# The first transfers of a cross-attention and mixture-of-experts kernel in another order, one of them cut in four

## The chip, the cores and the metric

The kernel runs on one core of a Trainium2 chip. A core has five engines with a sequencer each: TensorE (PE in the profile, with PEld for its weight loads), VectorE (DVE), ScalarE (ACT), GpSimd (POOL) and SyncE (SP), which in this kernel issues every transfer between HBM and the on-chip memory. The metric is the device time of one execution, in microseconds (us); less is better.

## The reference, cut to what matters

```python
x = x + xattn(layernorm(x), ctx, ctx, pos, mask, Wq, Wk, Wv, Wo)   # 8 x 128 tokens of 512; 32 heads, 8 key/value heads of 128
x = x + ffn(layernorm(x), ...)                                      # router, 16 experts (4 groups, 2 kept, top 2), 2 shared

def xattn(query, key, value, pos, mask, Wq, Wk, Wv, Wo):
    q, k, v = query @ Wq, key @ Wk, value @ Wv       # split into heads
    q, k = rope(q, cos[pos], sin[pos]), rope(k, cos[pos], sin[pos])
    scores = where(mask == 0, -1e9, q @ k.T / sqrt(128))
    return (softmax(scores) @ v) @ Wo                # each key/value head serves 4 query heads
```

Everything is float32. The queries come from the layer-normalised x, the keys and values from ctx, which is not normalised.

## The kernel before, in words

The 1,024 tokens are 8 tiles of 128, in two halves of 4 tiles. One group g of 8 holds one key/value head and its 4 query heads; `attend(g)` runs ten steps per group, in which projections of the next group's heads stand between the scores and products of this one's. After the 8 groups come the router and 18 experts. To keep float32 precision, each operand is split in a rounded part ("hi") and a remainder ("lo"), and each product is three matmuls (L433 to L435).

The change concerns the prologue, ahead of `attend(0)`. There is no scheduler: each engine's program is written out by hand, in one function per engine, and engines wait for each other by semaphores. All transfers are issued by SP (L379 on), one behind the other on one queue.

The prologue does two things with the data that arrives first.

- **x, first half** (`sb_acc`, L382): DVE takes mean and variance of 4 tiles (`tile_stats`, L1005 and L1007), casts the positions to float (L1119), works out the inverse standard deviation in a chain of small operations (`invert_std`, L347 to L356), normalises the 4 tiles (`normalise`, L1013), and PE transposes them (`turn_tile`, L482). ACT rounds each transposed tile (`turn_hi`, L688) and DVE takes the remainder (`turn_lo`, L1019).
- **ctx, first half** (`ctx_raw`, a part of the buffer `sb_q_t`, L387): PE transposes 4 tiles with the identity `ident` (L386), ACT and DVE split them in the same way. There is no work of DVE ahead of the transposes.

The order on DVE is fixed: statistics of x, positions, inverse deviation, normalised tiles, one position one-hot, then the remainders of the 4 ctx tiles, then those of the 4 x tiles:

```python
dve.wait_ge(x_loaded[0], 16)
for b in range(TPH):
    tile_stats(b, b)
...
normalise(0, 1)
...
for b in range(TPH):
    turn_lo(b, ctx_hi[:, :, tile_cols(b)], ctx_lo[:, :, tile_cols(b)])
for b in range(TPH):
    turn_lo(TPH + b, act_hi[:, :, tile_cols(b)], act_lo[:, :, tile_cols(b)])
```

PE begins with the 4 ctx tiles, for which it waits for the whole first half of ctx, and goes on to the 4 x tiles. Tile b of x goes into the same PSUM bank as tile b of ctx, so its transposes wait for two things: that the tile is normalised, and that DVE has taken the remainder of ctx tile b out of the bank (`turned_split`). ACT's first work is the cast of the table of cosines and sines (L813), for which it waits for the transfer `rope` (L385). GpSimd (POOL) takes the remainder of that table and makes three one-hots of positions. PE looks up cosines and sines with these (`cos_sin`, L591 and L592), and projects the first heads; later in the prologue the second halves of x and ctx go through the same steps.

Of the kernel before, what the change touches and what calls it, by code (L numbers as in the profile page):

```python
# [35 lines left out]
TPH = B // 2  # L36
# [79 lines left out]
def build(nc, x, ctx_in, pos, mask, wq, wkv, wo, rw, rb, rbias, w12, w3, b3, rope, iota, ident_in, out):  # L116
# [4 lines left out]
    with ExitStack() as stack:  # L121
        def sb(name, shape, dt=F32):
            return stack.enter_context(nc.sbuf_tensor(f"sb_{name}", shape, dt))

        def sem(name):
            return stack.enter_context(nc.semaphore(f"s_{name}"))
# [36 lines left out]
        ident = sb("ident", [P, P])  # L163
# [15 lines left out]
        ctx_raw = q_t[:, :, HALF:T]  # L179
        ctx_raw2 = wo_raw  # L180
# [33 lines left out]
        ties = r3.rearrange("p b (i k) -> p b i k", i=RG)  # L214

        x_loaded = [sem(f"x_loaded{h}") for h in range(2)]
        ctx_loaded = [sem(f"ctx_loaded{h}") for h in range(2)]
        pos_loaded = sem("pos_loaded")
        mask_loaded = sem("mask_loaded")
        consts_loaded = sem("consts_loaded")  # L220
# [81 lines left out]
        def tile_cols(b):  # L302
            return slice(b * P, (b + 1) * P)
# [3 lines left out]
        def turn_bank(n):  # L307

            if n < 2 * B:
                return bank[4 + n % 4]  # L310
            return bank[(0, 1, 2, 3, 0, 1, 4, 5)[n - 2 * B]]

        def split_before(n):

            return n if n < STAGED[0] else n - len(STAGED)

        def ew_slot(e):

            return 2 if isinstance(e, int) and e == 1 else 0

        def ew3_raw(e):

            first = (E + 2) * at_start(e, 1)
            return ew3_both[:, first:first + E + 2]
# [54 lines left out]
        @block.sync  # L379
        def _(sp):  # L380
            halves = [slice(0, TPH), slice(TPH, B)]
            sp.dma_start(acc[:, halves[0], :], x[:, halves[0], :]).then_inc(x_loaded[0], 16)  # L382
            sp.dma_start(pos_i, pos).then_inc(pos_loaded, 16)
            sp.dma_start(iota_t[:], iota).then_inc(pos_loaded, 16)
            sp.dma_start(rope_tab, rope).then_inc(rope_loaded, 16)  # L385
            sp.dma_start(ident[:], ident_in).then_inc(consts_loaded, 16)  # L386
            sp.dma_start(ctx_raw, ctx_in[:, halves[0], :]).then_inc(ctx_loaded[0], 16)  # L387
            sp.dma_start(wkv_raw[:], wkv[0]).then_inc(wqkv_loaded, 16)
            sp.dma_start(wq_raw[:], wq[0]).then_inc(wq0_loaded, 16)
            sp.dma_start(mask_i, mask).then_inc(mask_loaded, 16)  # L390
            sp.dma_start(acc[:, halves[1], :], x[:, halves[1], :]).then_inc(x_loaded[1], 16)
            sp.dma_start(ctx_raw2[:], ctx_in[:, halves[1], :]).then_inc(ctx_loaded[1], 16)

            sp.wait_ge(turned, 3 * TPH)
            sp.dma_start(wo_raw[:], wo[0]).then_inc(wo_loaded, 16)
            with sp.Fori(1, G) as g:

                sp.wait_ge(wqkv_split, g * NW)
                sp.dma_start(wq_raw[:], wq[bass.ds(g, 1)].rearrange("a p j c n -> p (a j) c n")).then_inc(wqkv_loaded, 16)
                sp.dma_start(wkv_raw[:], wkv[bass.ds(g, 1)].rearrange("a p j c n -> p (a j) c n")).then_inc(wqkv_loaded, 16)  # L400
                sp.wait_ge(wo_split, g * J)
                sp.dma_start(wo_raw[:], wo[bass.ds(g, 1)].rearrange("a p j n -> p (a j) n")).then_inc(wo_loaded, 16)

            sp.wait_ge(wqkv_split, G * NW)
            sp.dma_start(rw_sb, rw).then_inc(router_loaded, 16)
            sp.dma_start(rb_sb, rb).then_inc(router_loaded, 16)
            sp.dma_start(rbias_sb, rbias).then_inc(router_loaded, 16)
            for e in range(2):
                sp.dma_start(ew_raw[:, ew_slot(e):ew_slot(e) + 2], w12[e]).then_inc((ew0_loaded, ew_loaded)[e], 16)
            sp.wait_ge(wo_split, G * J)  # L410
            for e in range(2):
                sp.dma_start(ew3_raw(e), w3[e]).then_inc((ew30_loaded, ew3_loaded)[e], 16)
            sp.wait_ge(b3_cleared, 1)
            for i in range(3):
                sp.dma_start(b3_raw[i * BLOCK:i * BLOCK + NE + 1, :], b3).then_inc(b3_loaded, 16)
            with sp.Fori(2, NX) as e:
                sp.wait_ge(ew_split, e * 2)
                sp.dma_start(ew_raw[:, 0:2], w12[bass.ds(e, 1)].rearrange("a p j c n -> p (a j) c n")).then_inc(ew_loaded, 16)

                sp.wait_ge(ew3_split, e)  # L420
                sp.wait_ge(h_done, e * 2)
                sp.dma_start(ew3_raw(e), w3[bass.ds(e, 1)].rearrange("a p n -> p (a n)")).then_inc(ew3_loaded, 16)
            for b in range(B):

                sp.wait_ge(y_added, (NX - 1) * B + b + 1)
                sp.dma_start(out[:, b, :], acc[:, b, :]).then_inc(stored, 16)
            sp.wait_ge(stored, B * 16)

        @block.tensor
        def _(pe):  # L430
# [34 lines left out]
            def turn_tile(src, n):  # L465

                if n == 2 * B + TPH - 1:
                    pe.wait_ge(scores_capped, G * B)
                if n - 2 * B in (4, 5):
                    pe.wait_ge(h_done, 1)  # L470
                if n - 2 * B in (6, 7):

                    pe.wait_ge(y_added, n - 2 * B - 5)

                earlier_tile = n - TPH
                if n in range(TPH, 2 * B):
                    if earlier_tile in STAGED:
                        pe.wait_ge(staged, earlier_tile - STAGED[0] + 1)
                    else:
                        pe.wait_ge(turned_split, split_before(earlier_tile) + 1)  # L480
                for c in range(C):
                    ins = pe.transpose(turn_bank(n)[:, tile_cols(c)], src[:, c * P:(c + 1) * P], ident[:, :])  # L482
                ins.then_inc(turned, 1)
# [98 lines left out]
            def cos_sin(h):  # L582


                for c in range(PC):
                    n = h * PC + c
                    if n < HOTS_POOL:
                        pe.wait_ge(pool_hot_ready, n + 1)
                    else:
                        pe.wait_ge(hot_ready, n + 1 - HOTS_POOL)  # L590
                    pe.matmul(bank[2 + h][:, :], tab_lo[:, c, :], one_hot[n % 4], start=(c == 0), stop=False)  # L591
                    pe.matmul(bank[2 + h][:, :], tab_hi[:, c, :], one_hot[n % 4],  # L592
                              start=False, stop=(c == PC - 1)).then_inc(hot_used, 1)

            pe.wait_ge(consts_loaded, 16)
            pe.wait_ge(ctx_loaded[0], 16)
            for b in range(TPH):
                turn_tile(ctx_raw[:, b, :], b)
            for b in range(TPH):
                pe.wait_ge(normed_ready, b + 1)  # L600
# [5 lines left out]
            pe.wait_ge(turned_split, 2 * TPH)  # L606
            project(PROLOGUE_Q[0], -1)
            cos_sin(1)
            pe.wait_ge(ctx_loaded[1], 16)
            for b in range(TPH):  # L610
                turn_tile(ctx_raw2[:, b, :], STAGED[b])
            for n in PROLOGUE_Q[1:] + PROLOGUE_V[:1]:
# [692 lines left out]
```

## Time and profile before

| | |
|---|---|
| time, median of 3 runs | 949.88 us (949.62 to 952.02) |
| the profiled execution: span from the first to the last instruction | 947.9 us |
| median time less that span | 1.98 us |
| busy, share of the span | PE 96%, DVE 71%, ACT 36%, POOL 32% |
| end of the prologue: first matmul of the scores (L540) | 55.47 us |
| mean TensorE clock granted | 0.992 of full speed |

The profiled execution has no time of its own beside its span; the runs that are timed are others. All times of the rows are in us from the start of the span. A wait is the idle time of an engine ahead of an instruction, put down to what released it last. In the chain of waits, each piece is what the next one waited for, followed back from the last instruction. The tile names are those of the buffers, so `sb_q_t<-ctx_in` is the load of the first half of ctx, and `sb_v_t<-rope` that of the table. In the stretches, PEclk is the TensorE clock granted, as a share of full speed (1.00 is 2.4 GHz, 0.50 is 1.2 GHz).

### The profile page before, as it was taken

What the parts mean: (1) busy time and instruction counts of PE and PEld (TensorE: products, weight loads), DVE (VectorE), ACT (ScalarE), POOL (GpSimd) and SP (SyncE); (2) the same over time, 40 slices, a digit from 0 to 9 for tenths busy, and PEclk for the clock granted to TensorE, in tenths of its full rate; (3) what the DMA queues carried; (4) which work ended last, traced back from release to release, by engine and by line L of the source; (5) the groups of instructions that cost most, each with busy time, mean ns of one, the idle gap of its engine ahead of it and who ended that gap; (6) DMA issues with size and microseconds to landing.
All of it is one profiled execution on the core that took longest, in us unless ns stands there. A gap on an engine that the chain in (4) does not pass through costs nothing.

```text
span 947.9 us, 12956 instructions
## 1 busy us (share of the span) xinstructions
PE 906.1 (96%) x4400; PEld 756.2 (80%) x4400; DVE 676.5 (71%) x1071; ACT 338.7 (36%) x911; POOL 299.7 (32%) x291
## 2 busy tenths in 40 slices
PE   3889999999999999999999999989999999999998
PEld 3678888888888888888888888767778888888886
DVE  6898868868869869869878868865765454645455
ACT  3444434334434433424425424542342222222221
POOL 3653343334324325225325324241113131222221
PEclk9999999999999999999999999999999999999999
DMA  7210100101011011011011010000111121111112
GB/s 302 112 45 1 67 23 24 50 17 44 13 54 44 0 66 44 0 66 44 0 66 44 0 46 23 1 27 1 33 36 64 33 66 33 51 48 44 55 44 89
DMA packets 11979, 43.25 MB, mean 46 GB/s; under 512 B 1795, under 2 KB 1923, under 8 KB 9526
## 3 DMA queue, kind: packets, MB, share of 16 engines
q1 hardware_dynamic: 11958, 42.97, 12.8%
q8 instruction: 13, 0.21, 0.1%
q14 instruction: 8, 0.07, 0.0%
HBM read 40.87 MB, written 2.10 MB: 45 GB/s over the span
## 4 chain that ended last, share of the span: by engine, by line
PE 76%; DVE 17%; ACT 3%; issue 2%; DMA 1%; POOL 0%; DVEq 0%; ACTq 0%; POOLq 0%
PE bank_ps L433 23%; PE bank_ps L435 23%; PE bank_ps L434 22%; PE bank_ps L540 3%; PE bank_ps L548 2%; ACT sb_probs L781 2%; DVE sb_rope_b L1042 2%; DVE sb_rope_b L1041 2%; DVE sb_probs L1071 2%; DVE sb_rope_a L1040 2%; DVE sb_capped L1050 2%; DVE sb_q_t L1013 1%; DVE sb_neg_max L1055 1%; PE bank_ps L482 1%; DVE sb_stats L1005 1%
## 5 line engine op out<-in xcount | busy, mean ns | idle before, releaser
L433 PE MATMUL bank_ps<-sb_act_hi,sb_wq_lo 128*128 128x512 f32 x544 | 216.9, 399 | 5.3 <-DVE sb_rope_b L1042 4.2
L435 PE MATMUL bank_ps<-sb_act_hi,sb_wq_hi 128*128 128x512 f32 x544 | 212.8, 391 | 0.0
L434 PE MATMUL bank_ps<-sb_act_lo,sb_wq_hi 128*128 128x512 f32 x544 | 212.4, 390 | 0.0
L878 POOL TENSOR_TENSOR sb_wq_lo<-sb_wq_raw,sb_wq_hi 128x512 fp32r<-128x512 f32 x68 | 87.5, 1298 | 297.9 <-ACT sb_wq_hi L741 196.0
L781 ACT ACTIVATE sb_probs<-sb_capped,sb_neg_max 128x128 f32<-128x128 f32 x256 | 100.4, 393 | 94.4 <-DVE sb_neg_max L1055 94.4
L433 PEld LDWEIGHTS bank_ps<-sb_act_hi,sb_wq_lo 128*128 128x128 f32 x544 | 102.5, 188 | 27.0 <-DVE sb_rope_b L1042 4.7
L911 POOL TENSOR_TENSOR sb_q_t<-sb_rope_a,sb_rope_b 128x512 f32<-128x512 f32 x64 | 82.4, 1287 | 121.3 <-DVE sb_rope_b L1042 121.3
L435 PEld LDWEIGHTS bank_ps<-sb_act_hi,sb_wq_hi 128*128 128x128 f32 x544 | 102.4, 188 | 22.3
L434 PEld LDWEIGHTS bank_ps<-sb_act_lo,sb_wq_hi 128*128 128x128 f32 x544 | 102.7, 189 | 20.3
L1098 DVE SCALAR_TENSOR_TENSOR sb_rope_b<-bank_ps,sb_wo_raw,sb_rope_a 128x512 f32<-128x512 f32 x36 | 27.0, 750 | 115.2 <-PE bank_ps L435 114.5
L433 PE MATMUL bank_ps<-sb_wo_hi,sb_o_lo 128*128 128x512 f32 x256 | 101.5, 397 | 2.2 <-DVE sb_o_lo L1083 2.2
L1111 DVE SCALAR_TENSOR_TENSOR sb_acc<-bank_ps,sb_wkv_raw,sb_acc 128x512 f32<-128x512 f32 x144 | 98.6, 744 | 1.9 <-PE bank_ps L435 1.0
L435 PE MATMUL bank_ps<-sb_wo_hi,sb_o_hi 128*128 128x512 f32 x256 | 99.8, 390 | 0.0
L434 PE MATMUL bank_ps<-sb_wo_lo,sb_o_hi 128*128 128x512 f32 x256 | 99.7, 390 | 0.0
L789 ACT CAST sb_o_hi<-bank_ps 128x512 fp32r<-128x512 f32 x64 | 37.7, 588 | 116.0 <-PE bank_ps L435 116.0
L774 ACT CAST sb_probs_hi<-bank_ps 128x512 fp32r<-128x512 f32 x64 | 37.7, 589 | 97.5 <-PE bank_ps L548 97.5
L540 PEld LDWEIGHTS bank_ps<-sb_k_t,sb_q_t 128*128 128x128 f32 x512 | 66.6, 192 | 4.4
L1071 DVE TENSOR_TENSOR sb_probs<-sb_probs,sb_row_inv 128x512 f32<-128x512 f32 x64 | 66.9, 1045 | 2.2
L540 PE MATMUL bank_ps<-sb_k_t,sb_q_t 128*128 128x128 f32 x512 | 67.5, 275 | 0.0
L878 POOL TENSOR_TENSOR sb_wo_lo<-sb_wo_raw,sb_wo_hi 128x512 fp32r<-128x512 f32 x32 | 42.3, 1350 | 72.1 <-ACT sb_wo_hi L718 72.1
L763 ACT CAST sb_ctx_hi<-sb_rope_b 128x512 fp32r<-128x512 f32 x36 | 22.5, 625 | 107.5 <-DVE sb_rope_b L1098 107.5
L433 PEld LDWEIGHTS bank_ps<-sb_wo_hi,sb_o_lo 128*128 128x128 f32 x256 | 48.1, 188 | 12.5 <-DVE sb_o_lo L1083 2.9
(153 smaller groups left out, 1621.3 us busy)
## 6 DMA issues: line engine op xcount, KB each, us to landing
sb_wq_raw<-w SPq DMA_DIRECT2D x18, 512.0 KB, 3.3
sb_wq_raw<-wq SPq DMA_DIRECT2D x8, 1024.0 KB, 4.8
sb_wo_raw<-wo SPq DMA_DIRECT2D x8, 1024.0 KB, 4.8
sb_wo_raw<-w SPq DMA_DIRECT2D x18, 257.0 KB, 2.6
sb_wkv_raw<-wkv SPq DMA_DIRECT2D x8, 512.0 KB, 5.5
sb_acc<-x SPq DMA_DIRECT2D x2, 1024.0 KB, 9.1
out<-sb_acc SPq DMA_DIRECT2D x8, 256.0 KB, 2.0
sb_q_t<-ctx_in SPq DMA_DIRECT2D x1, 1024.0 KB, 7.5
```

The lines of the kernel that those rows point to most:

```text
L433: pe.matmul(out_ap, st_lo, mv_hi, start=first, stop=False)
L434: pe.matmul(out_ap, st_hi, mv_lo, start=False, stop=False)
L435: return pe.matmul(out_ap, st_hi, mv_hi, start=False, stop=last)
L540: ins = pe.matmul(bank[2 + s % 2][:, tile_cols(j)], q_t[:, j, tile_cols(s)], k_t[:, tile_cols(s)], start=True, stop=True)
L774: nc.scalar.copy(probs_hi[:, :], bank[4][:, :]).then_inc(probs_hi_done, 1)
L781: ins = nc.scalar.activation(probs[:, s % 2, j, :], capped[:, s % 2, j, :], ACT.Exp, bias=neg_max[:, s % 2, j:j + 1], scale=1.0, accum_out ...
L789: nc.scalar.copy(o_hi[:, :, :], bank[5][:, :].rearrange("p (j t) -> p j t", j=J)).then_inc(o_hi_done, 1)
L878: return nc.gpsimd.tensor_tensor(dst, raw, hi.bitcast(F32), ALU.subtract)
L911: nc.gpsimd.tensor_tensor(dst, rope_a[:, part, :], rope_b[:, part, :], ALU.add).then_inc(roped, 1)
L1071: nc.vector.tensor_tensor(probs[:, s % 2, :, :], probs[:, s % 2, :, :], row_inv[:, s % 2, :].unsqueeze(2).to_broadcast([P, J, P]), ALU.mul ...
L1098: nc.vector.scalar_tensor_tensor(out=h_t[:, h, :], in0=inner_bank(e, h, 1)[:, :], scalar=ew3_raw(e)[:, E + 1:E + 2], in1=silu_t[:, h, :], ...
L1111: nc.vector.scalar_tensor_tensor(out=acc[:, b, :], in0=bank[4 + b % 4][:, :], scalar=gates[:, b, bass.ds(e, 1)], in1=acc[:, b, :], op0=ALU ...
```

## The change

The identity (64 KB) and the first half of ctx (1,024 KB) are issued ahead of the first half of x (1,024 KB), the positions (512 KB), the index column (2 KB) and the rope table (256 KB). The first half of ctx is issued as 4 transfers of 256 KB, one for each tile, each with a semaphore of its own, and PE waits for each tile ahead of its transposes and no longer for the whole. The other transfers keep their order. The semaphore of the second half of ctx has another name.

```diff
@@ -214,7 +214,8 @@
-        ctx_loaded = [sem(f"ctx_loaded{h}") for h in range(2)]
+        ctx_tile_loaded = [sem(f"ctx_tile_loaded{b}") for b in range(TPH)]
+        ctx2_loaded = sem("ctx2_loaded")
@@ -379,17 +380,18 @@
             halves = [slice(0, TPH), slice(TPH, B)]
+            sp.dma_start(ident[:], ident_in).then_inc(consts_loaded, 16)
+            for b in range(TPH):
+                sp.dma_start(ctx_raw[:, b, :], ctx_in[:, b, :]).then_inc(ctx_tile_loaded[b], 16)
             sp.dma_start(acc[:, halves[0], :], x[:, halves[0], :]).then_inc(x_loaded[0], 16)
             sp.dma_start(pos_i, pos).then_inc(pos_loaded, 16)
             sp.dma_start(iota_t[:], iota).then_inc(pos_loaded, 16)
             sp.dma_start(rope_tab, rope).then_inc(rope_loaded, 16)
-            sp.dma_start(ident[:], ident_in).then_inc(consts_loaded, 16)
-            sp.dma_start(ctx_raw, ctx_in[:, halves[0], :]).then_inc(ctx_loaded[0], 16)
             sp.dma_start(wkv_raw[:], wkv[0]).then_inc(wqkv_loaded, 16)
...
-            sp.dma_start(ctx_raw2[:], ctx_in[:, halves[1], :]).then_inc(ctx_loaded[1], 16)
+            sp.dma_start(ctx_raw2[:], ctx_in[:, halves[1], :]).then_inc(ctx2_loaded, 16)
@@ -593,8 +595,8 @@
             pe.wait_ge(consts_loaded, 16)
-            pe.wait_ge(ctx_loaded[0], 16)
             for b in range(TPH):
+                pe.wait_ge(ctx_tile_loaded[b], 16)
                 turn_tile(ctx_raw[:, b, :], b)
@@ -606,7 +608,7 @@
-            pe.wait_ge(ctx_loaded[1], 16)
+            pe.wait_ge(ctx2_loaded, 16)
```

The queue of SP at the start of the program, before. The two-number shapes are partitions x elements; `sb_acc<-x` is the first half of x.

```order
L382 DMA sb_acc<-x 128x2048
L383 DMA sb_capped<-pos 128x1024
L384 DMA sb_iota_t<-iota 128x4
L385 DMA sb_v_t<-rope 128x512
L386 DMA sb_ident<-ident 128x128
L387 DMA sb_q_t<-ctx_in 128x4x512
L388 DMA sb_wkv_raw<-wkv 128x1024
L389 DMA sb_wq_raw<-wq 128x2048
```

And the same place after the change.

```order
L383 DMA sb_ident<-ident 128x128
L385 DMA sb_q_t<-ctx_in 128x512 x4
L386 DMA sb_acc<-x 128x2048
L387 DMA sb_capped<-pos 128x1024
L388 DMA sb_iota_t<-iota 128x4
L389 DMA sb_v_t<-rope 128x512
L390 DMA sb_wkv_raw<-wkv 128x1024
L391 DMA sb_wq_raw<-wq 128x2048
```

The load of x has moved from the first place to the sixth: five transfers now stand ahead of it. From the weights on (`sb_wkv_raw<-wkv`) the order is as it was.

The first instructions of PE before; L482 is the transpose of `turn_tile`, four to a tile, and the waits are those of the instruction in whose row they stand.

```order
L482 MATMUL bank_ps<-sb_ident,sb_q_t 128x128 [waits s_ctx_loaded0,s_consts_loaded]
L482 MATMUL bank_ps<-sb_ident,sb_q_t 128x128 x15
L482 MATMUL bank_ps<-sb_ident,sb_q_t 128x128 [waits s_turned_split,s_normed_ready]
L482 MATMUL bank_ps<-sb_ident,sb_q_t 128x128 x3
L482 MATMUL bank_ps<-sb_ident,sb_q_t 128x128 [waits s_turned_split,s_normed_ready]
```

And after the change (the line numbers are two higher).

```order
L484 MATMUL bank_ps<-sb_ident,sb_q_t 128x128 [waits s_ctx_tile_loaded0,s_consts_loaded]
L484 MATMUL bank_ps<-sb_ident,sb_q_t 128x128 x3
L484 MATMUL bank_ps<-sb_ident,sb_q_t 128x128 [waits s_ctx_tile_loaded1]
L484 MATMUL bank_ps<-sb_ident,sb_q_t 128x128 x3
L484 MATMUL bank_ps<-sb_ident,sb_q_t 128x128 [waits s_ctx_tile_loaded2]
L484 MATMUL bank_ps<-sb_ident,sb_q_t 128x128 x3
L484 MATMUL bank_ps<-sb_ident,sb_q_t 128x128 [waits s_ctx_tile_loaded3]
L484 MATMUL bank_ps<-sb_ident,sb_q_t 128x128 x3
L484 MATMUL bank_ps<-sb_ident,sb_q_t 128x128 [waits s_turned_split,s_normed_ready]
```

The 16 transposes of ctx are the same; three waits have come in between them. The transposes of x behind them wait for the same two semaphores as before. No other engine's instructions move.

## Rows read from the trace of the kernel before

**Rows 1.** Chain of waits, first 62 us: start us, length us, what.

```profile
0.73 5.33 DMA sb_acc<-x
...
17.69 0.61 DVE sb_ctx_lo L1019
18.44 3.48 PE bank_ps L482 x16
...
42.50 0.79 PE bank_ps L433
...
52.15 2.68 PE bank_ps L482 x12
```

**Rows 2.** Waits of PE, first 56 us: us in total, times, longest us.

```profile
PE bank_ps L482 <- DMA sb_q_t<-ctx_in: 11.1, 1, 11.1
PE bank_ps L433 <- DVE sb_rope_b L1042: 4.2, 1, 4.2
PE bank_ps L482 <- DVE sb_ctx_lo L1019: 3.7, 1, 3.7
```

**Rows 3.** Waits of DVE, first 56 us.

```profile
DVE sb_stats L1005 <- DMA sb_acc<-x: 6.1, 1, 6.1
DVE sb_rope_a L1040 <- PE bank_ps L435: 2.4, 1, 2.4
```

**Rows 4.** Transfers issued, to landing: count, KB, us (rw from the whole run).

```profile
sb_acc<-x SPq DMA_DIRECT2D x1, 1024.0 KB, 5.3
sb_v_t<-rope SPq DMA_DIRECT2D x1, 256.0 KB, 6.0
...
sb_q_t<-ctx_in SPq DMA_DIRECT2D x1, 1024.0 KB, 7.5
...
sb_ident<-ident SPq DMA_DIRECT2D x1, 64.0 KB, 5.5
...
sb_wkv_raw<-rw SPq DMA_DIRECT2D x1, 32.0 KB, 1.7
```

**Rows 5.** Instructions of SP in order of time: start us, us.

```profile
0.73 0.40 SPq L382 DMA_DIRECT2D sb_acc<-x  x1
...
2.84 0.65 SPq L386 DMA_DIRECT2D sb_ident<-ident  x1
3.53 0.45 SPq L387 DMA_DIRECT2D sb_q_t<-ctx_in  x1
```

**Rows 6.** Stretches: length, busy us (x) by engine, PEclk, DMA share, GB/s.

```profile
1.50:3.50 2.00, 0.00 (x0) 0.00 (x0) 0.00 (x0) 0.51 (x1) 0.00 (x0) 1.00 0.86 225
3.50:5.00 1.50, 0.00 (x0) 0.00 (x0) 0.00 (x0) 0.00 (x0) 0.00 (x0) 1.00 0.95 388
5.00:8.00 3.00, 0.00 (x0) 0.00 (x0) 1.85 (x5) 0.00 (x0) 0.00 (x0) 1.00 1.01 371
8.00:11.00 3.00, 0.00 (x0) 0.00 (x0) 2.86 (x8) 0.62 (x1) 1.51 (x2) 1.00 1.07 414
...
42.50:45.50 3.00, 3.00 (x7) 2.42 (x8) 2.05 (x3) 0.00 (x0) 2.97 (x3) 0.50 0.19 78
...
52.30:55.70 3.40, 3.40 (x18) 3.40 (x18) 3.37 (x7) 1.76 (x3) 0.00 (x0) 0.51 0.00 0
```

**Rows 7.** Instructions in order of time: start us, us, engine, what, idle before.

```profile
8.14 0.62 ACT L813 CAST sb_wkv_hi<-sb_v_t 128x512 fp32r<-128x512 f32 x1 [6.13 <-DMA sb_v_t<-rope]
...
11.13 3.65 PE L482 MATMUL bank_ps<-sb_ident,sb_q_t 128*128 128x128 f32 x16 [11.13 <-DMA sb_q_t<-ctx_in]
...
35.11 1.16 DVE L350 TENSOR_SCALAR sb_rstd<-sb_var_eps 128x4 int32<-128x4 int32 x1
...
36.19 1.30 POOL L878 TENSOR_TENSOR sb_wkv_lo<-sb_wkv_raw,sb_wkv_hi 128x512 fp32r<-128x512 f32 x1
...
37.55 1.20 DVE L353 TENSOR_TENSOR sb_tmp<-sb_rstd 128x4 f32<-128x4 f32 x1
...
38.78 0.16 DVE L354 TENSOR_TENSOR sb_tmp<-sb_tmp,sb_minus_half 128x4 f32<-128x4 f32 x1
```

## The prediction

> **What bounds the kernel now.** I read the page's busy shares first. PE is busy 96% of the span, so over most of the program only PE's own work counts; the change touches none of it after 31 us. What is left is the prologue, up to the first scores at 55.47 us: whatever moves that point moves the end, because behind it PE hardly waits.
>
> Next I read the waits of PE in the prologue [rows 2]. The longest by far is for the first half of ctx, 11.1 us. It invites the reading that an earlier ctx saves time. But a wait is worth something only if nothing else ends at the same place. Behind the 16 transposes of ctx (11.13 to 14.78 us [rows 7]) PE waits again, 3.7 us, for DVE's remainder of ctx tile 0 [rows 2]. So the transposes could have come 3.7 us later without loss.
>
> Then the chain of waits [rows 1] and DVE's own waits [rows 3]. The chain begins with the transfer of x (0.73 us, 5.33 long), goes through DVE's work on x to the first remainder of ctx (17.69), then to PE's transposes of x (18.44). DVE waits 6.1 us for x, and after that only for PE, 2.4 us, at a place where PE had itself waited 4.2 us for DVE [rows 2, 3]. From the landing of x to the scores there is thus no slack on DVE that would swallow a later start. Of all waits of the first 62 us three name a transfer: PE for ctx, DVE for x, and ACT for the rope table (6.13 us, to 8.14 [rows 7]). Only that for x is on the chain.
>
> **The change part by part.** *ctx and identity earlier.* Bytes on the queue: 64 KB (0.066 MB) and one tile (0.262 MB). At the 225 GB/s of the first stretch [rows 6] the tile's 0.328 MB are through 1.5 us after the data begin, at 3.0. x had its 1.049 MB through at 5.0 to 5.1 and landed at 0.73 + 5.33 = 6.06 [rows 1], so I add 1.0 for the landing, and 0.2 for a gap (below): PE starts near 4.2 instead of 11.13. The other tiles come 0.262 / 0.388 = 0.7 us apart [rows 6], faster than PE turns one (3.65 / 4 = 0.91 [rows 7]). The batch ends near 7.9. Worth to the end: nothing. Its followers are ACT's rounding, which waits for ACT's own cast of the rope table, and DVE's remainders, which stand behind all of DVE's work on x. Of the 3.7 us wait on DVE it makes one of 3.7 + 3.2 + 6.9 = 13.8 us. The three added waits of PE have only the rest of this batch behind them, and cost nothing for the same reason.
>
> *x later.* Five transfers, 0.066 + 1.049 = 1.114 MB, now stand ahead of x. I work out when 1.049 MB and when 2.163 MB were through in the trace of before [rows 6]: 225 x 2.0 + 388 x 1.5 = 1.032 MB at 5.0 us, so x ended at 5.05; 371 x 3.0 = 1.113 more gives 2.145 at 8.0, so 2.163 ends at 8.05. Delay 3.0 us. This way the slow start of the queue (225 GB/s) is paid by ctx and no longer by x, once in either order. Low end: all of the 1.114 MB at the best rate of these stretches, 414 GB/s, is 2.7. High end: from the landing of rope (2.12 issued + 6.0 = 8.1) to that of ctx (3.53 + 7.5 = 11.0) [rows 4, 5] identity and ctx took 2.9; to it comes the issue of the identity, 3.53 - 2.84 = 0.69 us until the next can be issued [rows 5], which is not hidden while the queue is empty: 3.6. The identity's own bytes fill 0.066 / 0.225 = 0.3 of the 0.69, so up to 0.4 is a gap. I take half, 0.2, and get 3.2 us: x lands at 9.3. Cutting ctx in four costs three more issues of 0.46 us, under the 0.6 to 0.7 us for which one tile's data occupy the queue, so it starves nothing.
>
> The Trainium skill speaks against the cut: "DMA: Bandwidth & Descriptors", section "Rules for kernel authors", wants at least 1 MiB in one transfer for full bandwidth, and its "Anatomy of one DMA" gives each a fixed part of 2.0 us. If that part were paid in turn, five transfers would hold x back by an estimated 10 + 2.6 = 12.6 us. The trace bears that out only for a transfer alone: rope and identity, 256 and 64 KB, landed 0.3 us apart (8.1 and 2.84 + 5.5 = 8.3 [rows 4]).
>
> *rope, positions, index column later.* The positions follow x as before, and DVE uses them after 3.2 us of statistics. The rope table lands as much later as x, so ACT casts it near 11.3 (8.14 before). ACT then rounds four ctx tiles and one weight, five operations of the size of that cast (0.62 us), so it is done near 11.3 + 6 x 0.62 = 15.0; DVE takes the first remainder at 17.69 + 3.2 = 20.9. Covered by 5.9 us. If that cover went, each us more of ACT's lateness would be one more at the end.
>
> *Weights, mask, second halves.* The same bytes stand ahead of them. Three more issues make 1.4 us more of issuing, with the queue full until 20 us; none of them is waited for in the trace of before.
>
> *Sum.* DVE starts 3.2 us later, and everything of the prologue that hangs on it, PE's transposes of x (18.44 becomes 21.6) and the scores (55.47 becomes 58.7), moves by the same. Against the profiled execution: 947.9 + 3.2 = 951.1 us of span. The median of the runs stands 1.98 above that span, and with the same difference the time is 949.88 + 3.2 = 953.1 us.
>
> **The rivals.**
>
> *A, ctx was the bound.* PE starts 6.9 us earlier, and the end with it: 949.88 - 6.9 = 943.0. For it stands only the size of the wait; against it PE's second wait and DVE's place in the chain [rows 1, 2]. It is decided at one place: PE's transposes of x would have to start before 18.4 us, which needs DVE's remainder of ctx earlier than DVE has x normalised. DVE's order forbids that.
>
> *B, DVE's stall beside GpSimd goes.* Three small operations of DVE, 35.11 to 38.7 us, take 1.16 to 1.20 us each where the next takes 0.16 [rows 7], each ending with an operation of GpSimd (one of them at 36.19). If the shift put them beside no GpSimd work, about 3 x 1.0 = 3.1 us came back: 950.0, no change. For it: the rope table and GpSimd's weight splits follow other transfers than x. Against: at that place GpSimd itself waits for DVE's rotation, so both move together.
>
> *C, the clock.* TensorE runs at half clock (1.2 GHz) in 42.5 to 45.5 and in 52.3 to 55.7 [rows 6], both behind waits for DVE (4.2 us ahead of the first [rows 2]). Half of each is what it costs, 1.5 and 1.7 us. A shifted program may lose one of these or get one more: 953.1 - 1.6 = 951.5 or 954.7. The idle time ahead of both remains, so neither is likely. Beside this: the Trainium skill ("TensorE: Matmul & The Clock Gate", section "What's actually happening") says that the gate keeps a time of its own that the kernel's start does not reset, so that the same kernel draws a different number of slow matmuls. One trace can't show that; the 2.4 us between the runs of before would agree.
>
> *D, transfers serve one another in parallel.* If the queue worked on several at once, x would not wait for ctx: 949.9. Against it: landings come in the order of issue and at the pace of the bytes [rows 4, 6].
>
> *E, each transfer pays its own latency in turn.* The smallest alone took 1.7 us [rows 4]; five of them and the bytes make 8.5 + 2.7 = 11.2 us, 961.1. The 0.3 us between rope and identity speak against it. It is the skill's rule above, in the rows' numbers.
>
> **How the numbers follow.** A measurement of this kernel tells about 0.3% (2.85 us) from no change: faster below 947.0, slower above 952.7. My forecast, 953.1, has 0.67; its own range is 952.0 to 954.4 (2.7 and 3.6 us of delay, with 0.5 to 0.8 for the run). Four fifths of it lie above 952.7: 0.53 slower, 0.14 same. A has 0.04 (faster); B 0.08 (same, 0.01 of it faster); C 0.09 with a stretch lost (same) and 0.06 with one more (slower); D 0.04 (same); E 0.02 (slower). Together: faster 0.05, same 0.34, slower 0.61. The predicted time is 953.1. The range 951.3 to 954.9 takes in the forecast and both cases of C, and leaves out A, B, D and E, 0.18.
>
> **What would show it.** In the profile after: PE's first transpose near 4.2 us; DVE's first statistics near 9.3 (8.8 to 9.7); ACT's cast of the table near 11.3; PE's wait for the remainder of ctx near 13.8 us instead of 3.7, its transposes of x at 21.6; the first scores at 58.7. I am wrong if x lands before 8.5, if DVE has a new wait between x and the transposes, or if the scores come less than 2 us later though x does: then DVE had slack that these rows do not show.

## The result, and the profile after

| | before | after |
|---|---|---|
| time, median of 4 runs | 949.78 us (949.62 to 952.02) | 955.87 us (954.93 to 956.57) |
| ratio, with its 95% interval | | 1.0059 [1.0045, 1.0073] |
| span of the profiled execution | 947.9 us | 953.5 us |

The change makes the kernel slower, as forecast, but by 5.6 us of span (0.59%) and not by 3.2: 955.87 lies above the range of 951.3 to 954.9. Beside two later sets of runs (953.93 and 954.71 us, ratios 1.0044 and 1.0048) the first result is the high one of three. The later two medians lie inside the range, but that is the width of the range and not the forecast: x lands at 10.0 us there, outside the 8.8 to 9.7 that was named. The mean loss of the three is about 4.8 us, half as much again as forecast.

The chain of waits of the changed kernel, first 62 us (start us, length us, what), answers to [rows 1].

```profile
3.07 8.45 DMA sb_acc<-x
...
23.87 3.65 PE bank_ps L484 x16
...
48.13 0.80 PE bank_ps L435
```

x is still what the prologue hangs on. It is issued at 3.07 us and lands at 11.52, not at 6.06 (5.46 later). PE's transposes of x begin at 23.87 (18.44 before, 5.43 later), the projection at 48.13 (42.50, 5.63 later), the first scores at 61.07 (55.47, 5.60 later). The delay of x goes through to the scores.

The waits of the first 60 us (us in total, times, longest), against [rows 2, 3].

```profile
PE bank_ps L484 <- DVE sb_ctx_lo L1021: 13.9, 1, 13.9
...
ACT sb_wkv_hi L815 <- DMA sb_v_t<-rope: 11.6, 1, 11.6
DVE sb_stats L1007 <- DMA sb_acc<-x: 11.5, 1, 11.5
...
PE bank_ps L484 <- DMA sb_q_t<-ctx_in: 6.1, 2, 4.6
```

PE waits less for ctx (6.1 for 11.1 us) and 13.9 us for DVE, where it had waited 3.7: what it saved at the load it sits out one wait later. The 6.1 us are two waits, and the second is the first sign of what went beyond the forecast. Instructions of PE in order of time:

```profile
4.57 2.79 PE L484 MATMUL bank_ps<-sb_ident,sb_q_t 128*128 128x128 f32 x12 [4.57 <-DMA sb_q_t<-ctx_in]
8.90 1.11 PE L484 MATMUL bank_ps<-sb_ident,sb_q_t 128*128 128x128 f32 x4 [1.54 <-DMA sb_q_t<-ctx_in]
23.87 2.37 PE L484 MATMUL bank_ps<-sb_ident,sb_q_t 128*128 128x128 f32 x10 [13.86 <-DVE sb_ctx_lo L1021]
```

Three tiles of ctx came in time, the fourth at 8.9 us. The stretches of the changed kernel (columns as in [rows 6]; the last two numbers are the share of time in which the 16 DMA engines were busy, and GB/s):

```profile
1.50:3.50 2.00, 0.00 (x0) 0.00 (x0) 0.00 (x0) 0.51 (x1) 0.00 (x0) 1.00 0.66 175
3.50:5.00 1.50, 0.43 (x2) 0.46 (x3) 0.00 (x0) 0.00 (x0) 0.00 (x0) 1.00 0.91 309
5.00:8.00 3.00, 2.36 (x12) 1.91 (x10) 0.00 (x0) 0.00 (x0) 0.00 (x0) 1.00 0.90 315
8.00:11.00 3.00, 1.11 (x4) 0.71 (x4) 0.00 (x0) 0.00 (x0) 0.00 (x0) 1.00 0.98 388
```

By 8.0 us 0.350 + 0.464 + 0.945 = 1.76 MB had moved. The fourth ctx tile ends 1.11 MB down the queue and yet lands only at 8.9. So over 0.6 MB that stands behind it had moved before it was complete. Which part of it was late, these rows don't show. And x's last byte, 2.163 MB down, would by these rates be through at 8.0 + 0.40 / 0.388 = 9.0 us, 0.9 to 1.0 later than the 8.05 of the forecast; it lands 2.5 us behind that, where before the landing came 1.0 us behind the bytes. The excess over the forecast is thus two things here, a lower rate (0.9 to 1.0 us) and a later landing (1.5).

### The profile page after: what moved, and what is told of

The parts are those of the page before. It is cut to its first block, busy times and chain, and to the rows that moved or that the text cites. A ratio compares the mean times of both kernels' runs of the same rounds, so it can differ in the third digit from the quotient of the medians.

```text
span 953.5 us, 12959 instructions
## 1 busy us (share of the span) xinstructions
PE 906.8 (95%) x4400; PEld 756.6 (79%) x4400; DVE 676.3 (71%) x1071; ACT 337.3 (35%) x911; POOL 299.7 (31%) x291
## 4 chain that ended last, share of the span: by engine, by line
PE 76%; DVE 17%; ACT 3%; issue 2%; DMA 1%; POOL 1%; SPq 0%; DVEq 0%; ACTq 0%; POOLq 0%
PE bank_ps L435 23%; PE bank_ps L437 23%; PE bank_ps L436 23%; PE bank_ps L542 3%; PE bank_ps L550 2%; ACT sb_probs L783 2%; DVE sb_probs L1073 2%; DVE sb_rope_b L1044 2%; DVE sb_rope_b L1043 2%; DVE sb_rope_a L1042 1%; DVE sb_capped L1052 1%; DVE sb_q_t L1015 1%; DVE sb_neg_max L1057 1%; DVE sb_stats L1007 1%; DMA sb_acc<-x 1%
## 5 line engine op out<-in xcount | busy, mean ns | idle before, releaser
L437 PEld LDWEIGHTS bank_ps<-sb_act_hi,sb_wq_hi 128*128 128x128 f32 x544 | 102.5, 188 | 22.2
```

Source lines behind the costliest of these rows:

```text
L437: return pe.matmul(out_ap, st_hi, mv_hi, start=False, stop=last)
```

## The experiments

All compare with the kernel before on the same chip. The landing of x is read from a single profile each; the medians are over 5 to 11 runs. The kernel before had medians of 949.69 to 950.82 us beside them, so the ratios compare better than the times. In the code, lines without a change are left out at `...`.

**Order alone.** Theories: R, the excess comes from the 2 KB rows of ctx; C, from the cut in four.

```diff
+            sp.dma_start(ident[:], ident_in).then_inc(consts_loaded, 16)
+            sp.dma_start(ctx_raw, ctx_in[:, halves[0], :]).then_inc(ctx_loaded[0], 16)
             sp.dma_start(acc[:, halves[0], :], x[:, halves[0], :]).then_inc(x_loaded[0], 16)
...
-            sp.dma_start(ident[:], ident_in).then_inc(consts_loaded, 16)
-            sp.dma_start(ctx_raw, ctx_in[:, halves[0], :]).then_inc(ctx_loaded[0], 16)
```

> Identity and the first half of ctx ahead of x, ctx in one transfer of 1,024 KB as before the change (nothing cut). In the changed kernel x landed at 11.54 us, 5.5 later than before and 2.3 later than forecast. Theory R (rows): the 2.3 us come from ctx's 2 KB rows, which the just started queue serves slowly and unevenly over its DMA engines, cut or not: x lands at 11 to 12 us and the time is 955 to 956. Theory C (cut): the 2.3 us come from the four transfers with a completion each: without the cut x lands at 9.1 to 9.5 and the time is 952.9 to 953.3. Either way the time less that of the kernel before equals the delay of x's landing within 0.7 us.

Measured: 954.31 us, ratio 1.0040 [1.0027, 1.0054]. Its stretches, and DVE's first instruction:

```profile
1.50:3.50 2.00, 0.00 (x0) 0.00 (x0) 0.00 (x0) 0.50 (x1) 0.00 (x0) 1.00 0.58 153
3.50:5.00 1.50, 0.00 (x0) 0.00 (x0) 0.00 (x0) 0.00 (x0) 0.00 (x0) 1.00 0.97 371
5.00:8.00 3.00, 1.57 (x8) 1.60 (x9) 0.00 (x0) 0.00 (x0) 0.00 (x0) 1.00 1.06 438
...
21.80:27.20 5.40, 5.36 (x21) 5.00 (x22) 4.46 (x7) 2.86 (x5) 0.49 (x1) 0.50 0.00 0
...
55.20:58.90 3.70, 2.73 (x21) 2.21 (x22) 3.67 (x7) 2.12 (x4) 1.13 (x1) 1.00 0.00 0
```

```profile
8.95 0.69 DVE L1005 BATCH_NORM_STATS2 sb_stats<-sb_acc 128x6 f32<-128x512 f32 x1 [8.95 <-DMA sb_acc<-x]
```

x is there at 8.9 us, 2.9 after the kernel before: the order by itself costs what its bytes say, and the 2 KB rows run at 438 GB/s. R falls. C is left, though x came even earlier than it had said (9.1 to 9.5). But the time missed both predictions (4.1 over, not 2.9), and this profile shows four things behind x.

First, the later rope table sets GpSimd's first operation (12.27 to 13.93 us) beside DVE's first small one, which takes 1.23 us instead of 0.15. Later ones of the chain are shorter than before, so that DVE begins to normalise 8.04 us after its start, before 7.57: 0.5 us net.

```profile
12.73 1.23 DVE L347 TENSOR_SCALAR sb_var_eps<-sb_mean_var 128x4 f32<-128x4 f32 x1
```

Second, PE's clock stays at half to 27.2 us, over 21 instructions. In the kernel before it rose at 21.6, behind this stretch:

```profile
18.40:21.60 3.20, 3.16 (x15) 3.19 (x16) 2.94 (x5) 1.50 (x3) 0.00 (x0) 0.50 0.48 197
```

By PE's transposes of the second half of x (55.27 us, before 50.74) another 1.2 us are lost. Third, at full clock from 55.2 us on, where [rows 6] had 0.51 ahead of the scores, 1.1 us come back: one slow stretch got longer and one went, which is rival C in both its cases. This is read off the rows; no run has one without the other. The first scores, at 58.86, are only 0.5 us later than x explains. Fourth, from there to the end of the span it takes 893.6 us and not 892.4; this stretch differs between profiles of one program too (last section).

**Order alone, long rows.** The order is that of the run above.

```diff
-        ctx_raw = q_t[:, :, HALF:T]
+        ctx_raw = acc[:, TPH:B, :]
...
+            sp.wait_ge(turned, TPH)
             sp.dma_start(acc[:, halves[1], :], x[:, halves[1], :]).then_inc(x_loaded[1], 16)
```

> As the order alone (identity and whole ctx ahead of x), but the first half of ctx goes to a place where its rows are 8 KB in one piece (the place of the second half of x, which is loaded after PE has transposed ctx, by 13 us, and used only after 30 us), and not 2 KB. Theory R: the queue serves it as it served x before: x lands at 9.0 to 9.6, time 952.7 to 953.5, 2 to 3 us less than with 2 KB rows. Theory C (the cut) and a theory L (the first megabyte is slow whatever its rows, but this is paid once) expect no difference between this one and the order alone.

x at 8.7 us instead of 8.9, 952.98 us, ratio 1.0033 [1.0021, 1.0045]. The row length moves the landing by 0.2 us; R is done with. The time is 2.7 us over the kernel before, as much as x is late (2.65).

**Cut alone.** The order of the kernel before, with four transfers in ctx's old place.

```diff
+            for b in range(TPH):
+                sp.dma_start(ctx_raw[:, b, :], ctx_in[:, b, :]).then_inc(ctx_tile_loaded[b], 16)
             sp.dma_start(wkv_raw[:], wkv[0]).then_inc(wqkv_loaded, 16)   # behind x, pos, iota, rope, ident
```

> The order of the kernel before (x first), only ctx cut in four 256 KB transfers with a semaphore each. Both theories of the delay have x land at 6.1 us, as before. DVE bounds the prologue, so the time is 949.8, within 0.5, though PE's first transpose comes near 9 us instead of 11.1. If PE's wait for ctx had been worth something, 948 or less.

949.85 us, ratio 0.9998 [0.9989, 1.0007]. PE's first transpose came at 9.9 us for 11.1 (near 9 was expected), and the end did not move: PE's wait for ctx is worth nothing. But the cut costs the queue here too. The same two stretches, first of the cut alone, then of the kernel before:

```profile
7.50:8.50 1.00, 0.00 (x0) 0.00 (x0) 0.96 (x4) 0.47 (x1) 0.00 (x0) 1.00 0.94 238
8.50:9.50 1.00, 0.00 (x0) 0.00 (x0) 0.96 (x3) 0.15 (x1) 0.78 (x1) 1.00 0.82 236
```

```profile
7.50:8.50 1.00, 0.00 (x0) 0.00 (x0) 0.93 (x5) 0.36 (x1) 0.00 (x0) 1.00 1.04 402
8.50:9.50 1.00, 0.00 (x0) 0.00 (x0) 0.97 (x4) 0.26 (x1) 0.66 (x1) 1.00 1.04 403
```

So it is not a matter of the queue's start alone.

**The changed kernel again, twice.**

> The changed kernel once more, for the spread of x's landing: if the uneven DMA engines are a matter of the execution, x lands somewhere else in 9.3 to 12 us and the time with it (953 to 956); if it is a matter of the program, at 11.5, within 0.3, and 955.4 to 956.5.

> The changed kernel a third time, for the spread of x's landing between executions: 11.54 and 10.0 us so far, and 10.5 with the same transfers and PE kept busy. I expect 10 to 11.6, and a time of 953.6 to 956, as much over the kernel before as x is late plus 0 to 1.3 us for the clock.

x came at 10.0 us both times, the fourth ctx tile without a second wait of PE; 953.93 us, ratio 1.0044 [1.0030, 1.0057], and 954.71, ratio 1.0048 [1.0034, 1.0062]. The 11.5 of the first profile is the far end of a spread. What stays in all three is the lower rate. The stretches of the third:

```profile
3.50:5.00 1.50, 0.63 (x3) 0.66 (x4) 0.00 (x0) 0.00 (x0) 0.00 (x0) 1.00 1.04 309
5.00:8.00 3.00, 2.85 (x15) 2.27 (x13) 0.00 (x0) 0.00 (x0) 0.00 (x0) 1.00 0.97 307
```

Adding up the stretches as above gives an estimate of when x's last byte is through. The landing is taken as DVE's start.

| | last byte (estimate) | x lands | behind it |
|---|---|---|---|
| before | 5.05 us | 6.08 us | 1.0 us |
| order alone (ctx in one) | 7.97 | 8.95 | 1.0 |
| ctx in four, three times | 9.04, 8.90, 9.04 | 11.54, 10.02, 9.98 | 2.5, 1.1, 0.9 |

So the forecast's 1.0 us for the landing holds in the repeats, and it is the bytes that come about 1.0 us later with the cut. The other 1.5 us are of the first profile alone.

**Cut in two, and in eight.**

```diff
-            for b in range(TPH):
-                sp.dma_start(ctx_raw[:, b, :], ctx_in[:, b, :]).then_inc(ctx_tile_loaded[b], 16)
+            for i in range(2):
+                sp.dma_start(ctx_raw[:, 2*i:2*i+2, :], ctx_in[:, 2*i:2*i+2, :]).then_inc(ctx_tile_loaded[i], 16)
...
# or, in eight: for each tile b
+                for half_p in (slice(0, P // 2), slice(P // 2, P)):
+                    sp.dma_start(ctx_raw[half_p, b, :], ctx_in[half_p, b, :]).then_inc(ctx_tile_loaded[b], 16)
```

> The changed kernel with the first half of ctx in two transfers of 512 KB and not four of 256. x landed at 8.9 us with ctx in one piece and at 10.0 and 11.5 with four. Theory C (each cut lets the DMA engines drift apart while the queue is starting): x lands at 9.3 to 10.0, between the two. If it's only the issue time of SP (0.47 us for each transfer), 9.4. Time 953 to 954.5; the median alone will hardly tell, the landing will.

> The changed kernel with each ctx tile in two transfers of 64 partitions (eight of 128 KB ahead of x, rows of 2 KB as before). x has landed at 8.9 us with one, 9.6 with two, 10.0 to 11.5 with four. Theory N (each transfer more at this place costs 0.3 to 0.8 us): 11.5 to 13, time 955.5 to 957.5. If the cost is only in SP's issue (0.46 us each, hidden while data are behind), 10 to 11 still.

x at 9.6 us with two (954.76 us, 1.0047 [1.0033, 1.0061], 0.3 above the range expected) and at 12.2 with eight (956.48 us, 1.0065 [1.0052, 1.0079]). With eight the bound is another one: SP needs 5.01 us to issue them and x is issued only at 6.24.

```profile
1.18 5.01 SPq L386 DMA_DIRECT2D sb_q_t<-ctx_in  x8
6.24 0.58 SPq L387 DMA_DIRECT2D sb_acc<-x  x1
```

```profile
3.50:5.00 1.50, 0.00 (x0) 0.00 (x0) 0.00 (x0) 0.00 (x0) 0.00 (x0) 1.00 0.68 201
5.00:8.00 3.00, 2.55 (x10) 1.85 (x11) 0.00 (x0) 0.00 (x0) 0.00 (x0) 1.00 0.85 197
```

128 KB every 0.63 us are 208 GB/s, and that is about the rate seen. With four, issuing (256 KB every 0.47 us, 560 GB/s) is not the bound, and the rate still is about 310. In these runs more transfers are also smaller ones; number and size were not told apart.

**Cut by partitions** (32 partitions, all tiles, to a transfer), with 2 KB rows and with 8 KB rows.

```diff
+            for b in range(TPH):
+                quarter = slice(b * P // 4, (b + 1) * P // 4)
+                sp.dma_start(ctx_raw[quarter], ctx_in[quarter, halves[0], :]).then_inc(ctx_tile_loaded[b], 16)
```

> The changed kernel with the first half of ctx cut in four by partitions (32 each, all four tiles) and not by tiles; PE waits for all four. Number, size (256 KB) and row length (2 KB) of the transfers are those of the changed kernel. Theory C (the number of transfers at the head of the starting queue lets the DMA engines drift apart) has x land at 10 to 11.5 us, as in the changed kernel (11.5, 10.0 and 10.5 so far). Theory T (it's the cut across tiles, which makes each transfer take a quarter of every row) has it land at 8.7 to 9.3, as with ctx in one piece.

> The same cut by partitions, ctx going to the place where its rows are 8 KB in one piece, so each transfer is 32 rows of 8 KB. If the number of the packets that each engine handles in its share of a transfer matters (2 here, 8 to 32 before), x lands at another time than in the cut by partitions with 2 KB rows; if only the number of transfers matters, at the same, within 0.5 us.

x at 10.6 us in both; 954.08 us, 1.0042 [1.0028, 1.0055], and 954.46 us, 1.0047 [1.0033, 1.0060]. Theory T falls: it isn't the cut across tiles. But the way there differs, so it is no clean proof that only the number counts. The stretches of the one with 2 KB rows:

```profile
3.50:5.00 1.50, 0.00 (x0) 0.00 (x0) 0.00 (x0) 0.00 (x0) 0.00 (x0) 1.00 1.06 228
5.00:8.00 3.00, 0.00 (x0) 0.00 (x0) 0.00 (x0) 0.00 (x0) 0.00 (x0) 1.00 1.07 249
```

Here the DMA engines are busy all the time at 60% of the rate of ctx in one piece (371 to 438), so each packet takes longer.

**The identity alone in front.**

```diff
+            sp.dma_start(ident[:], ident_in).then_inc(consts_loaded, 16)
             sp.dma_start(acc[:, halves[0], :], x[:, halves[0], :]).then_inc(x_loaded[0], 16)
```

> The kernel before with the 64 KB identity alone issued ahead of x. It tells what one small transfer at the head of the queue costs: by its bytes 0.2 to 0.3 us; by the gap of SP's issue 0.5 to 0.7: x lands at 6.3 to 6.8 instead of 6.1, and the time is 950.1 to 950.6 (0.1 to 0.7 over the kernel before).

x at 6.6 us, 950.51 us, ratio 1.0009 [1.0000, 1.0018]. One small transfer at the head costs x 0.5 us.

**x in four instead of ctx.**

```diff
+            for b in range(TPH):
+                sp.dma_start(acc[:, b, :], x[:, b, :]).then_inc(x_tile_loaded[b], 16)
```

> The kernel before with its order kept, and x's first half (and not ctx) cut in four with a semaphore each, for which DVE waits tile by tile. If the landing of x is what the prologue hangs on, DVE starts near 4 us instead of 6.1, works 0.8 us on each tile, and the end comes earlier by what the last tile allows: by 2 us (947.8) if the tiles land 0.7 us apart, by 0 to 1 if the cut lets the last one drift as in the changed kernel, where the last ctx tile landed 2.3 us behind its due time.

949.74 us, ratio 1.0001 [0.9991, 1.0010]. DVE begins at 3.77 us, 2.3 earlier, but then waits 0.9 us more for the index column behind it, and its small operations meet GpSimd's; normalising begins at 13.61 us, before at 13.65. The head start is given back within 10 us: a third bound stands right behind x. (The profiled run was the slowest, 952.25 us; its scores come at 56.65 us, 1.2 later than before, which the median doesn't show.)

**PE kept busy.** PE makes transposes of the identity, which nobody reads, where it waits for DVE.

```diff
             for b in range(TPH):
                 turn_tile(ctx_raw[:, b, :], b)
+            for _ in range(90):
+                pe.transpose(bank[0][:, 0:P], ident[:, :], ident[:, :])
...
# in the "kept busy" kernels 26, 85 or 100 here, and also 30 ahead of project(PROLOGUE_Q[3]) and 6 ahead of each late x tile, into bank[2]
```

> The changed kernel, and behind the transposes of ctx PE makes 90 transposes of the identity into a bank that is free, whose result nobody reads, while it waits for DVE (13.8 us). Theory K (the clock costs part of what x's delay does not explain): PE's 16 transposes of x take 1.9 to 2.2 us instead of 3.65, the first look-ups behind them run at full clock, and the time falls by 1.5 to 2.5 us to about 952. If DVE alone paces the prologue there, PE's speed is worth under 0.5 us. If it is worth more, the same holds for the kernel before, where the idle time is 3.7 us.

> The kernel before, and PE fills three idle places of the prologue with transposes of the identity that nobody reads (26 behind the ctx transposes, 30 ahead of the last query projection, 6 ahead of each late x tile). Theory K: PE's clock stays full through the prologue. The transposes of x take 2.4 us as in the changed kernel kept busy (3.5 before), the projection at 42.5 us runs at 0.23 us a matmul, not 0.43 (1.4 us less), the late transposes lose another 0 to 1. Time 947 to 948, 2 to 3 us under the kernel before, and with less spread. If DVE paces all of these, under 0.5 us.

The changed kernel with the one stretch filled: 953.41 us, 1.0040 [1.0026, 1.0054], x at 10.5 us. Its transposes of x take 2.42 us instead of 3.65 (1.9 to 2.2 were expected). The first scores follow DVE's start by 48.4 us and not by 49.5, so the fill is worth 1.1 us in this profile, less than the 1.5 to 2.5 of theory K. The kernel before with all three filled: **946.95 us, ratio 0.9967 [0.9954, 0.9979]**, and faster than both kernels. Its scores start at 52.63 us, 2.8 earlier. The granted clock reads 1.00 in all its stretches. Here the column has to be read with care: up to its first fall it reads 1.00 in every profile, yet 16 transposes under it (those of ctx before, those of x after the change) take 3.65 us, as long as those of x at 0.50 in the order alone. PE's own pace tells more: 4 to 5 transposes in 0.5 us up to 16.5 us, 7 from 17.0 on.

Where [rows 6] had 0.50 at 42.5, it has

```profile
41.00:44.50 3.50, 3.24 (x14) 2.71 (x15) 2.46 (x5) 0.00 (x0) 3.21 (x3) 1.00 0.25 103
```

With this the delay of x can be told from the clock:

> The kernel before with PE kept busy in the prologue's three idle places, again, as the base for the two next ones on the same chip. I expect 946 to 947.5 and x's landing at 5.9 to 6.1 us.

> Identity and whole ctx ahead of x (one transfer), PE kept busy in the same three places (85 transposes in the first). Without the clock's part, its time over the same kernel with the old order is the delay of x alone: 2.9 us by the landing of 8.9 seen. Theory R2 (the rest is the clock): 2.6 to 3.2. If something else of the order costs, 3.5 or more.

> The changed kernel with PE kept busy in the same three places (100 transposes in the first). Over the old order kept busy: the delay of x's landing in the four transfers, 4 to 5.4 us by the landings seen (10.0 to 11.5), so 950 to 952.5; over the order alone kept busy, 1 to 2.5 us for the cut.

| PE kept busy | x lands | first scores | median | ratio to the kernel before |
|---|---|---|---|---|
| order of before | 6.0 us | 52.76 us | 946.96 us | 0.9956 [0.9942, 0.9969] |
| order alone changed | 9.0 | 55.77 | 950.14 | 0.9995 [0.9986, 1.0004] |
| order and cut | 10.2 | 57.97 | 953.02 | 1.0023 [1.0014, 1.0033] |

Order alone: x 3.0 us later, scores 3.0 later, median 3.2 later. In both kernels the scores follow DVE's start by 46.7 to 46.8 us. So with the clock out of the way the forecast's sum is right for the order within 0.2 us. (DVE begins to normalise 7.6 us after its start in both, so what it loses to GpSimd in the order alone is absent here too, and the pair doesn't tell the clock from those 0.5 us.)

The cut adds 1.2 us to the landing in this profile and 2.2 to the scores (this execution had a last stretch at half clock, 22.2 to 25.6 us; its 16 transposes took 3.40 us), and 2.9 to the median. That is more than was expected, both over the order alone (1 to 2.5) and over the old order (6.1 for 4 to 5.4). The profiled run was the fastest of its ten (950.71), and its time behind the first scores, 890.9 us, is the shortest of all profiles (the others 891.2 to 893.8). How much of the median's 2.9 is x, the half clock or that last part, one profile can't say.

## Why the prediction was wrong

*What bounds the kernel: right.* In the ten kernels in which PE is not kept busy and x not cut, the first scores follow DVE's first statistics by 49.4 to 50.1 us. Most of them:

| | DVE starts | first scores | difference |
|---|---|---|---|
| before | 6.08 us | 55.47 us | 49.4 |
| cut alone | 5.85 | 55.27 | 49.5 |
| identity first | 6.61 | 56.19 | 49.6 |
| order alone | 8.95 | 58.86 | 49.9 |
| cut in two | 9.63 | 59.74 | 50.1 |
| changed, three times | 11.54, 10.02, 9.98 | 61.07, 59.48, 59.41 | 49.5, 49.5, 49.4 |
| cut in eight | 12.24 | 61.77 | 49.5 |

A microsecond of x is a microsecond of the first scores, over a span of 6 us. The three at 49.9 to 50.1 (order alone with 2 KB and with 8 KB rows, cut in two) are those in which DVE's first small operation met GpSimd (1.23 to 1.24 us). The even column hides, in the order alone and in the third profile of the changed kernel, a slow stretch that got longer and one that went. DVE showed no slack in this direction; an earlier x (x in four) does not pay, since the index column and GpSimd stand next.

*ctx and identity earlier is worth nothing: right.* PE started at 4.57 us (forecast 4.2) and waited 13.9 us (13.8); the cut alone left the time as it was. Rival A is shown false.

*x later: right in the bytes, wrong in the cut.* The order by itself delays x by 2.9 to 3.0 us; the bytes gave 3.0. The step that failed is the term of the cut: the sentence that the three more issues leave the queue fed ("it starves nothing"), so that the cut cost 0. The identity's and the cut's whole allowance was 0.2 us. With ctx in one, two, four and eight transfers x comes at 8.9, 9.6, 10.0 to 11.5 and 12.2 us: the cut in four costs 1.0 to 2.6 us.

The forecast compared the issue interval with the data of one tile and kept the rate of one piece. Between 3.5 and 8.0 us the five profiles with four tile transfers ahead of x show 305 to 335 GB/s, those with one piece 362 to 438, and x's last byte is through about 1 us later. The landing 1.0 us behind the last byte was right in three of the five (0.9 to 1.2); in the other two it was 1.7, and 2.5 in the first profile. The range's high end, 3.6 us of delay, came from an issue gap and left room for neither. That the two later medians fell inside the range is therefore luck: the term was missing there too.

*The Trainium skill's rule.* I had set aside the Trainium skill's rule for transfers of 1 MiB and more ("DMA: Bandwidth & Descriptors", "Rules for kernel authors"). Its direction was right and the runs agree with it: one megabyte in one piece ran at 362 to 438 GB/s between 3.5 and 8.0 us, in four at 305 to 335, in eight at 197 to 201. The fixed 2.0 us, which the Trainium skill gives on the same page in "Anatomy of one DMA", are there for transfers that GpSimd issues, which the prediction left out; these are SP's. Paid in turn (12.6 us; rival E, in the rows' numbers, 11.2) they were far off. Rivals D (x not delayed at all) and E are both shown false. Rope and identity landing 0.3 us apart, the row that I set against the rule, tells that latencies overlap, and nothing of the rate.

*rope later is covered: nearly.* ACT was done at 16.7 us, long before the 23.1 at which DVE needed it. But in the order alone the table's way through GpSimd met DVE's first small operation, 1.1 us for it and 0.5 net. That is rival B's mechanism, at another place and with the other sign. At rival B's own place nothing changed: the three operations took 1.16, 1.22 and 1.20 us before (the prediction has the middle one as at most 1.20) and, from 40.73 us on, 1.17, 1.23 and 1.21 after.

*The clock, rival C: real, and both ways.* Keeping PE busy is worth 3.1 to 3.9 us to the kernel before, of which its two profiles show 2.7 and 2.8 ahead of the first scores. The prediction named two slow stretches of the kernel before; there is a third, 18.4 to 21.6 us. In the order alone the time has 1.2 us over the landing (4.1 against 2.9), kept busy 0.2 (3.2 against 3.0). That isn't shown to be the prologue's clock: in the profile, whose span has 1.7 us over the landing, 0.5 lies ahead of the first scores, as much as DVE's meeting with GpSimd costs, and 1.2 behind them. In the first profile of the changed kernel the clock adds little: the scores moved 5.60 for 5.46 of x.

*Open.* Why the rate falls with the cut. In the first profile and in the cut alone the DMA engines stand idle for a part (share 0.82 to 0.94), in the third profile they are busy all the time at the same rate (1.04 and 0.97 at 309 and 307 GB/s), and in the cut by partitions packets take longer still (1.06 at 228 GB/s). No mechanism was isolated, and neither was the number of transfers from their size. Why x landed at 11.5 us once and at 10.0 to 10.5 in the other profiles with the same transfers isn't settled either.

## What to carry to other kernels

The longest wait in the list is not the one to remove: ask what ends at the same place next, and move first what the chain of waits begins with. A transfer set ahead of the critical one costs its bytes at the queue's rate, and cutting it costs again, here 0.4 to 0.9 us for each piece more; cut only what is used piece by piece on the path that sets the end. When TensorE's idle time is followed by stretches at half clock, filling it with throwaway work can be worth more than the order of the loads: here 3.1 to 3.9 us for 80 transposes.

## What the runs showed of the hardware

One more place was unexpected. The behaviour after the prologue isn't constant: from the first scores to the end of the span the kernel before took 892.4 us, the two profiles of the kernel before kept busy 891.2 and 893.7, though they are the same program. They differ near 625 us, behind the attention groups. First the faster, then the slower:

```profile
620.00:630.00 10.00, 7.30 (x40) 5.85 (x41) 8.78 (x17) 5.69 (x16) 1.96 (x3) 1.00 0.15 49
```

```profile
620.00:630.00 10.00, 7.27 (x31) 6.60 (x32) 6.31 (x13) 4.19 (x13) 1.57 (x3) 0.66 0.04 12
```

In the same 10 us the one gets through 40 matmuls at full clock, the other through 31 at 0.66. The 2.5 us between them are of the size of the spread of the runs of the kernel before (949.4 to 951.9 in a set of 20).

The mean granted clock of each run bears this out for the kernel before kept busy. Of its 11 runs the 3 with 1.000 took 945.1 to 945.7 us, the 5 with 0.998 took 946.9 to 947.1, the 3 with 0.996 took 947.9 to 948.4. In the kernel before, whose prologue has slow stretches of its own, the mean clock doesn't order the runs like this (0.992 went with 949.4 to 950.0 us, 0.996 with 950.5 to 950.9 in the first of its sets), so there the same cause is likely and not shown. Either way a median of few runs of this kernel carries an error of a microsecond that no change of the prologue explains.
